# The update bias of a graph layer, from a bias matmul to a fixed row of the one-hot matmul

**Profiler page.** One profiled execution on the slowest core, in us unless ns is written; L12 is line 12 of the kernel. 1 busy time (PEld: TensorE's weight loads), 2 busy tenths in 40 slices (PEclk: granted clock), 3 DMA queues, 4 the chain that ended last, 5 costly groups with the idle time before them and its releaser, 6 DMA issues.

```text
span 626.6 us, 19668 instructions
## 1 busy us (share of the span) xinstructions
PE 563.5 (90%) x4796; PEld 541.1 (86%) x4796; DVE 529.8 (85%) x2428; ACT 535.7 (85%) x2500; POOL 387.1 (62%) x396
## 2 busy tenths in 40 slices
PE   1364799999999999999999999999999999999771
PEld 0343799999999999999999999999999999999761
DVE  3980158989989899998989989899899999989986
ACT  0021499999999999999999999999999999999883
POOL 1877777777777777777776767677676776300000
PEclk9976799999999999999999999999999999999996
DMA  4213577887878888787887877878787787756642
GB/s 112 64 48 88 136 200 206 208 234 202 231 215 216 221 209 225 204 221 217 217 230 189 226 213 208 230 195 221 210 214 219 204 229 197 208 156 171 182 117 67
DMA packets 199095, 118.44 MB, mean 189 GB/s; under 512 B 15053, under 2 KB 192662, under 8 KB 198934
## 3 DMA queue, kind: packets, MB, share of 16 engines
q1 hardware_dynamic: 184822, 91.95, 52.2%
q0 software_dynamic: 12544, 25.72, 17.2%
q10 hardware_dynamic: 1696, 0.40, 0.3%
HBM read 79.04 MB, written 38.97 MB: 188 GB/s over the span
## 4 chain that ended last, share of the span: by engine, by line
PE 87%; DVE 5%; ACT 5%; issue 2%; DMA 1%; SPq 0%; DVEq 0%; ACTq 0%
PE ps_u L761 14%; PE ps_u L763 13%; PE ps_z L742 9%; PE ps_z L729 7%; PE ps_z L727 7%; PE ps_t L778 7%; PE ps_x L750 6%; PE ps_h L785 6%; PE ps_u L703 3%; PE ps_xs L710 3%; PE ps_xs L736 3%; PE ps_xd L710 3%; PE ps_z L703 2%; DMA halo_i<-in_dst 1%; ACT squares L555 1%
## 5 line engine op out<-in xcount | busy, mean ns | idle before, releaser
L466 POOL DMA_INDIRECT pair_rows<-in_x,gather_idx x392 | 386.9, 987 | 151.5 <-issue 112.9
L761 PE MATMUL ps_u<-u_x_gate,xT 128*128 128x129 f32 x784 | 151.7, 275 | 0.0
L763 PE MATMUL ps_u<-window,onehot 128*128 128x128 f32 x784 | 151.2, 274 | 0.0
L761 PEld LDWEIGHTS ps_u<-u_x_gate,xT 128*128 128x128 f32 x784 | 118.7, 191 | 1.6
L763 PEld LDWEIGHTS ps_u<-window,onehot 128*128 128x128 f32 x784 | 119.0, 192 | 0.0
L588 ACT ACTIVATE un<-ps_u,u_rstd 128x128 f32<-128x128 f32 x392 | 112.0, 372 | 3.2
L1100 DVE TENSOR_SCALAR out_rows<-y,y_small,y_rstd 128x128 f32<-128x128 f32 x392 | 110.5, 355 | 4.6 <-ACT y_rstd L611 4.6
L1048 DVE SCALAR_TENSOR_TENSOR y<-ps_h,gate_small,x_rows 128x128 f32<-128x128 f32 x392 | 109.8, 342 | 1.2 <-PE ps_h L785 1.2
L555 ACT ACTIVATE squares<-ps_u 128x128 f32<-128x128 f32 x392 | 105.7, 288 | 3.0 <-PE ps_u L763 2.9
L555 ACT ACTIVATION_READ_ACCUMULATOR squares<-ps_u 128x1 f32 x392 | 85.6, 219 | 0.0
L1055 DVE BATCH_NORM_STATS2 y_stats<-y 128x6 f32<-128x128 f32 x392 | 84.6, 278 | 0.0
(11 more groups left out here) (133 smaller groups left out, 1119.2 us busy)
## 6 DMA issues: line engine op xcount, KB each, us to landing
window<-rows_scratch SPq DMA_DIRECT2D x196, 129.0 KB
x_rows<-in_x SPq DMA_DIRECT2D x98, 256.0 KB
out<-out_rows SPq DMA_DIRECT2D x98, 256.0 KB
rows_scratch<-msg_rows SPq DMA_DIRECT2D x49, 258.0 KB, 3.1
pair_rows<-in_x,gather_idx POOLq DMA_INDIRECT x392
const_in<-in_constants SPq DMA_DIRECT2D x1, 1037.0 KB, 5.1
rows_scratch<-pad_rows SPq DMA_DIRECT2D x5, 64.5 KB, 2.7
weights<-in_L_gnn_msg_w ACTq DMA_DIRECT2D x1, 128.0 KB, 5.3
```

Source lines behind the costliest of these rows:

```text
L466: return nc.gpsimd.indirect_dma_start(rows[:, j * P:(j + 1) * P], None, x, bass.IndirectOffsetOnAxis(ap=offsets, axis=0))
L761: nc.tensor.matmul(u_tile(j, ROW), tile(xT[b], j), u_x_gate[:], start=False, stop=False, skip_group_check=True)
L763: last = nc.tensor.matmul(u_tile(j, P), tile(onehot[b], j), window[slot][:, j * ROW:j * ROW + P], start=False, stop=True, skip_group_check ...
```

**Starting point.**

| | us |
|---|---|
| median of 3 runs | 628.59 (627.44 to 630.83) |
| the profiled execution | 628.39 |
| its span, first to last instruction | 626.6 |
| busy in the span: PE, ACT, DVE, POOL | 563.5, 535.7, 529.8, 387.1 |
| TensorE weight loads | 541.1 |
| mean granted TensorE clock | 0.971 of full speed |

**Task.**

```
em       = relu(layer_norm(concat(x[src], x[dst]) @ msg_w + msg_b) * msg_g + msg_beta) * edge_weight
messages = segment_sum(em, dst) / (count + 1e-8), zero where no edge ends
gate     = sigmoid(x @ gate_w + gate_b)
h        = relu(layer_norm(concat(x, messages) @ upd_w + upd_b) * upd_g + upd_beta)
out      = layer_norm(x + gate * h + (1 - gate) * x)
```

**Patch.** The 128 rows of a window buffer are split: 16 fixed rows (partitions 0 to 15, FIXED) that no DMA writes, and 112 rows (partitions 16 to 127) that the window DMAs load. The fixed rows are written once in the set-up, for each of the four window buffers: zeros, and in row 0 the centred update bias, four times (once for each tile). Row 0 carries in its node column the number 2^60 (ALWAYS), and row 0 of the numbers that the one-hot compares with holds 2^60 too, so row 0 of every one-hot is all ones and the one-hot matmul adds the bias to every node. The bias matmuls of the update go away (L703 of `update`; those of `message` stay), and the first matmul of each tile now starts the sum. The gate's bias goes into the exponential's bias operand. The check of the windows asks for 112 rows instead of 128; for the reference's edges the longest reach from a window's start to the last edge of its tile is 102 rows. One base number a block replaces one a tile (`block_base`), so the constants lose 294 columns; they gain 128, since the numbers 0 to 127 (`iota_row`) now stand apart from the places that the one-hot compares with. The slow path adds the bias by itself.

```diff
@@ setup of tiles and constants
+ALWAYS = float(1 << 60)
+FIXED = 16
-        msg_bias, upd_bias = sb("msg_bias", [P, T, P], BF16), sb("upd_bias", [P, 2, ROW], BF16)
+        msg_bias = sb("msg_bias", [P, T, P], BF16)
+        gate_bias = sb("gate_bias", [P, 1])
-        bias_left = sb("bias_left", [P, 3, 2, ROW])
-        bias_part = sb("bias_part", [P, 3, 2, ROW], BF16)
-        bias_sum = sb("bias_sum", [P, 3, 2, ROW])
+        upd_bias = sb("upd_bias", [P, P])
+        bias_left = sb("bias_left", [P, 3, P])
+        bias_part = sb("bias_part", [P, 3, P], BF16)
+        bias_sum = sb("bias_sum", [P, 3, P])
...
             def load_window(k, b, at):
                 slot = 2 * (k.c % 2) + b
                 for i in range(2):
-                    sp.dma_start(window[slot][:].rearrange("p (a i h) -> p i a h", i=2, h=ROW)[:, i],
+                    sp.dma_start(window[slot][FIXED:P, :].rearrange("p (a i h) -> p i a h", i=2, h=ROW)[:, i],
                                  rows_dram[bass.ds(at + i * HALF, 2 * P), :].rearrange(
-                                     "(a p) h -> p a h", p=P)).then_inc(win_loaded[slot], 16)
+                                     "(a p) h -> p a h", p=P)[0:P - FIXED]).then_inc(win_loaded[slot], 16)
...
                 nc.scalar.activation(gate_exp[b][:].rearrange("p (a t) -> p a t", a=2).unsqueeze(3), u_gates,
-                                     ACT.Exp, scale=-1.0).then_inc(gate_exp_ready, 1)
+                                     ACT.Exp, bias=gate_bias[:], scale=-1.0).then_inc(gate_exp_ready, 1)
...
                 wait(pe, un_ready, k.at(4, 2 * b - 1 + a))
-                bias(ps_u[:, a * 512:a * 512 + 2 * ROW], upd_bias)
                 for j in (2 * a, 2 * a + 1):
-                    nc.tensor.matmul(u_tile(j, ROW), tile(xT[b], j), u_x_gate[:], start=False, stop=False,
+                    nc.tensor.matmul(u_tile(j, ROW), tile(xT[b], j), u_x_gate[:], start=True, stop=False,
                                      skip_group_check=True)
...
-            v.memset(bias_in[:, 0, P:ROW], 0.0)
+            for s in range(4):
+                last = v.memset(window[s][0:FIXED, :], 0.0)
+            link(last)
+            for s in range(4):
+                v.memset(window[s][0:1, :].rearrange("p (j h) -> p j h", h=ROW)[:, :, P:ROW], ALWAYS)
...
-            for i in range(2):
-                v.tensor_scalar(bias_left[:, 0, i, 0:P], bias_in[:, i, 0:P], bias_mean[:, i:i + 1], None, ALU.add)
-            v.tensor_copy(bias_left[:, 0, :, P:ROW], bias_in[:, :, P:ROW])
+            v.tensor_scalar(gate_bias[:], gate_b_in[:], -1.0, None, ALU.mult)
+            v.tensor_scalar(bias_left[:, 0], bias_in[:, 0], bias_mean[:, 0:1], None, ALU.add)
+            link(v.tensor_scalar(upd_bias[:], bias_in[:, 1], bias_mean[:, 1:2], None, ALU.add))
+            for s in range(4):
+                v.tensor_copy(window[s][0:1, :].rearrange("p (j h) -> p j h", h=ROW)[:, :, 0:P],
+                              upd_bias[0:1].unsqueeze(1).to_broadcast([1, T, P]))
...
-            for j in range(T):
-                v.tensor_copy(msg_bias[:, j], bias_sum[:, 2, 0, 0:P])
-            for j in range(2):
-                last = v.tensor_copy(upd_bias[:, j], bias_sum[:, 2, 1])
-            last.then_inc(params_ready, 1)
+            v.tensor_copy(msg_bias[:], bias_sum[:, 2].unsqueeze(1).to_broadcast([P, T, P])).then_inc(params_ready, 1)
...
-                link(v.tensor_scalar(ends[:], ends[:], float(P), block_start[:], ALU.subtract, ALU.is_gt))
+                link(v.tensor_scalar(ends[:], ends[:], float(P - FIXED), block_start[:], ALU.subtract, ALU.is_gt))
...
-                                       tile_base[:, bass.ds(k.at(2 * T, b * T), 1)], tiles(iota_block),
+                                       block_base[:, bass.ds(k.at(2, b), 1)], tiles(iota_block),
...
-    places = np.arange(T * P, dtype=np.float32)
+    places = np.repeat(np.arange(T * P, dtype=np.float32)[None, :], P, 0)
+    places[0] = ALWAYS
```

More of the change, by code:

```diff
@@ L51, in const_columns @@
 def const_columns(wt):
-    sizes = [P, T * P, 2 * T * P, 2 * T, 2, wt, 3, 1, T]
+    sizes = [P, P, T * P, 2 * T * P, 2 * T, 2, wt // T, 3, 1, T]
     return [sum(sizes[:i]) for i in range(len(sizes) + 1)]
@@ L77, in gnn_kernel @@
     MSG0 = PAD0 + -(-SPAN // P) * P
-    C_IDENT, C_IOTA, C_BOUND, C_BOUNDC, C_TBASE, C_TILE, C_PART, C_LIMIT, C_WIN, C_END = const_columns(WT)
+    C_IDENT, C_IOTA, C_PLACE, C_BOUND, C_BOUNDC, C_TBASE, C_BASE, C_PART, C_LIMIT, C_WIN, C_END = const_columns(WT)
     with ExitStack() as ctx:
@@ L96, in gnn_kernel @@
         iota_row = const_in[:, C_IOTA:C_IOTA + P]
-        iota_block = const_in[:, C_IOTA:C_IOTA + BN]
-        tile_base = const_in[:, C_TILE:C_TILE + WT]
+        iota_block = const_in[:, C_PLACE:C_PLACE + BN]
+        block_base = const_in[:, C_BASE:C_BASE + NB]
         ones = sb("ones", [P, P])
@@ L173, in gnn_kernel @@
         w_mean = sb("w_mean", [P, 4])
-        bias_in = sb("bias_in", [P, 2, ROW])
+        bias_in = sb("bias_in", [P, 2, P])
         bias_mean = sb("bias_mean", [P, 2])
-        bias_left = sb("bias_left", [P, 3, 2, ROW])
-        bias_part = sb("bias_part", [P, 3, 2, ROW], BF16)
-        bias_sum = sb("bias_sum", [P, 3, 2, ROW])
+        upd_bias = sb("upd_bias", [P, P])
+        bias_left = sb("bias_left", [P, 3, P])
+        bias_part = sb("bias_part", [P, 3, P], BF16)
+        bias_sum = sb("bias_sum", [P, 3, P])
+        gate_b_in = sb("gate_b_in", [P, 1])
         halo_i = sb("halo_i", [P, 2, P + 2 * REACH], I32)
@@ L509, in _ @@
                     act.dma_start(columns[:, i:i + 1], v.rearrange("(h a) -> h a", a=1)).then_inc(loaded, 16)
-                act.dma_start(bias_in[:, 1, P:ROW],
+                act.dma_start(gate_b_in[:],
                               gate_b.rearrange("(h a) -> h a", a=1).to_broadcast([P, 1])).then_inc(loaded, 16)
                 for i, v in enumerate((msg_b, upd_b)):
-                    act.dma_start(bias_in[:, i, 0:P], v.rearrange("(a h) -> a h", a=1).to_broadcast([P, P])).then_inc(
+                    act.dma_start(bias_in[:, i, :], v.rearrange("(a h) -> a h", a=1).to_broadcast([P, P])).then_inc(
                         loaded, 16)
@@ L906, in _ @@
             dve.wait_ge(consts_loaded, 16)
-            v.tensor_reduce(bias_mean[:], bias_in[:, :, 0:P], AX.X, ALU.add)
+            v.tensor_reduce(bias_mean[:], bias_in[:], AX.X, ALU.add)
             link(v.tensor_reduce(w_mean[:], weights[:], AX.X, ALU.add))
@@ L1135, in sum_by_node @@
                 for j in range(T):
+                    last = v.tensor_scalar(iota_block[0:1, j * P:(j + 1) * P], iota_row[0:1, :], float(j * P), None,
+                                           ALU.add)
+                link(last)
+                for j in range(T):
                     v.tensor_scalar(block_nodes[:, j * P:(j + 1) * P], iota_row, float(j * P), None, ALU.add)
@@ L1159, in sum_by_node @@
                         sums_read, 1)
+                    dve.wait_ge(sums_read, q + 2)
+                    v.tensor_tensor(r[:, :, 0:P], r[:, :, 0:P], upd_bias[:].unsqueeze(1).to_broadcast([P, T, P]),
+                                    ALU.add)
                     v.tensor_copy(r[:, :, P:ROW], node_col[:].unsqueeze(2)).then_inc(sums_ready, 1)
@@ L1194, in constants @@
     c[:, at[0]:at[1]] = np.eye(P)
-    c[:, at[1]:at[2]] = places[None, :]
-    c[:, at[2]:at[3]] = by_tile.reshape(1, -1)
-    c[:, at[3]:at[4]] = by_tile.T
-    c[:, at[4]] = rows * P
-    c[:, at[4] + 1] = (rows + P) * P
-    c[:, at[5]:at[6]] = firsts[None, :]
-    c[:, at[6]:at[7]] = np.eye(P)[:, :3]
-    c[:, at[7]] = limit
-    c[:, at[8]:at[9]] = HALF * np.arange(T)[None, :]
+    c[:, at[1]:at[2]] = rows[None, :]
+    c[:, at[2]:at[3]] = places
+    c[:, at[3]:at[4]] = by_tile.reshape(1, -1)
+    c[:, at[4]:at[5]] = by_tile.T
+    c[:, at[5]] = rows * P
+    c[:, at[5] + 1] = (rows + P) * P
+    c[:, at[6]:at[7]] = firsts[None, ::T]
+    c[:, at[7]:at[8]] = np.eye(P)[:, :3]
+    c[:, at[8]] = limit
+    c[:, at[9]:at[10]] = HALF * np.arange(T)[None, :]
     return c
```

**Estimate beforehand.** TensorE was taken as the steady part's bound, ScalarE 11.57 us behind. 628.39 - 17.6 (steady part) - 0.9 (last blocks) + 0.4 (set-up) = 610.3 us profiled, 610.5 for the median; range 606.5 to 617.0.

**Effect.** The kernel now needs 1.5% less time.

The changed kernel takes 619.12 us in the median of four runs (617.63 to 621.29), the kernel before 629.71 in the runs beside it (627.44 to 630.89). The ratio is 0.9845, with a 95% interval of 0.9822 to 0.9868. The forecast was 610.5 us, its range 606.5 to 617.0: the gain has the sign that was forecast and little more than half of its size, and the time lies outside the range. The profiled execution took 617.63 us, its span is 615.8.

The account below looks back on a forecast made before the run.

Parts of the forecast that it names:

- The removed matmuls: Steady part: four bias matmuls of 0.11 us a step go, TensorE alone comes down to 10.66 us, 19.8 us in all.
- Can ScalarE follow?: Steady part: ScalarE's waits for TensorE, 0.39 us a step, go; its list of 10.71 us sets the pace, gaining 17.6 us.
- Parts without a price: Gate exponential's bias column, one-hot, base columns and windows of 112 rows: each counted as costing or gaining nothing.
- The last blocks: From 582 us on: six bias matmuls on the chain go, saving 0.7 to 1.6 us, taken as 0.9.
- The set-up: Before the first windows: four VectorE copies added, six casts replaced by one, net -0.2 to +1.7 us, taken as +0.4.
- No change: Rival, steady part: ScalarE is the bound already and its late starts only echo its own lateness; 628.1 us, 5%.
- The forecast's other bound: Steady part: if only ScalarE's idle 11.57 us can go, the gain is 11.6 us instead of 17.6.
- Late windows: Rival, steady part: window loads land 0.2 us later than reckoned, steps take 10.9 us, 9.0 us come back; 619.5 us, 9%.
- Few DMA engines: Rival, window loads: 112-row loads run on few DMA engines, with four landing 2.4 us later; about 700 us, 3%.
- the slow path: Rival: a tile reaches beyond 112 rows and the slow path's f32 matmuls run, 17 ms; 1%.

Follow-up runs that it names:

- e1: The changed kernel with the gate's exponential taken without its bias column (gate's bias left out): 617.44 us, ratio 0.9809.
- e6: The changed kernel with u_ln of a pair's first block issued ahead of its gates' exponential on ScalarE: 616.79 us, ratio 0.9791.
- e14: e3 with VectorE's main loop begun elsewhere, so its branch stands ahead of msg_rows: 613.47 us, ratio 0.9748.
- e12: The changed kernel with VectorE's main loop begun elsewhere, so its branch stands ahead of msg_rows: 619.16 us, ratio 0.9834.
- e13: The changed kernel with u_ln ahead of the gates' exponential (e6) and VectorE's branch ahead of msg_rows (e12): 615.15 us, ratio 0.9772.
- e15: e13 with SyncE issuing a pair's window loads ahead of the second result's store: 612.55 us, ratio 0.9741.
- e4: The kernel before with a column of zeros as bias of the gate's exponential and nothing else: 630.62 us, ratio 1.0014.
- e5: The kernel before without a step's four bias matmuls, with a zero bias column in the gate's exponential, windows of 128 rows: 619.84 us, ratio 0.9860.
- e3: The kernel before without the update's bias matmuls, nothing in their place (update and gate bias left out): 616.02 us, ratio 0.9788.
- e16: The changed kernel with VectorE's main loop unrolled by 4 steps instead of 2: 620.26 us, ratio 0.9851.
- e8: The changed kernel with VectorE's main loop unrolled by 8 steps instead of 2: 637.22 us.
- e9: e3 with VectorE's main loop unrolled by 8 steps: 636.29 us.
- e10: The changed kernel with VectorE's loop unrolled by 8 and u_ln issued ahead of the gates' exponential on ScalarE: 636.65 us.

**Why the prediction was wrong in size and right in direction.**

*The removed matmuls.* Right in the mechanism: ScalarE sets the pace of the short step now, as the forecast had it. It is busy 98.5% of the time, and an edit on ScalarE alone shortens that step (10.78 to 10.72 in e1 and e6). The long step is not ScalarE's: e1 and e6 leave it at 10.91, where VectorE's branch sets it (10.76 in e14, with the branch moved). The shares of the chain don't tell this: in e12, whose steps have the mean length of the changed kernel's, the page gives ScalarE 60% and TensorE 15%.

*Can ScalarE follow?* This step failed, with 17.6 us forecast and 9.8 measured. The waits that it counted did go: on the mean of the steps between 100 and 560 us `z_rstd` to `hT` fell from 0.29 to 0.12 us and the accumulator read to `emT` from 0.29 to 0.14, 0.33 together, of the 0.39 forecast, and another 0.05 ahead of the squares behind `y_rstd`. The false sentence is "ScalarE's own list is then 11.10 - 0.39 = 10.71 us", which takes ScalarE's list for fixed and everything else for far behind. ScalarE's starts over the last 20 regular steps account for the whole difference between 11.09 us before and 10.84 now. Where the time from one start to the next has shrunk, at `hT` and `emT` above all, 0.43 us came back, somewhat more than the 0.39 forecast. But ScalarE's list has become 0.18 us longer: 0.11 by the column, and 0.07 from `u_ln` to `u_rstd`. VectorE's branch is hardly in this sum, because the column covers it; it keeps the step long as soon as the column goes. Against the forecast's step, three things took part of the gain back. The 46 steps are 0.176 us longer than 11.084 - 0.39 = 10.694, 8.1 us in all:

- 4.8 us: column and branch, which cover each other (10.845 in the changed kernel, 10.74 in e14; 46 x 0.105). e13 and e15 come to 10.72 with the column still there, but with the swap's shorter list.
- 1.2 us: single long steps (46 x (10.870 - 10.845)). Most coincide with late windows: VectorE waits 0.66 us for one at 116 us, 0.78 at 171.
- 2.1 us: what is left, 46 x (10.74 - 10.694). ScalarE's list itself has become longer also without the column: from `u_ln` to `u_rstd`, which needs its result, it is 0.32 us on the mean instead of 0.26, in e14 as in the changed kernel. Its durations grow along a row of instructions without a wait: the first accumulator read behind `hT` lasts 0.20 us and the fourth 0.23 in the fence above, and `u_ln` 0.31. I read this as starts that run ahead of ends, until an instruction that needs a result pays for it; no run tested it, and the cause of these 2.1 us stays open.

*Parts without a price.* The column at nothing was wrong. The argument was that `emT` has a column too. The group of the exponential says what it costs on 4 columns of PSUM, before

```profile
L571 ACT ACTIVATE gate_exp<-ps_u 128x4 f32<-128x4 f32 x98 | 17.7, 180 | 0.0
```

and after:

```profile
L576 ACT ACTIVATE gate_exp<-ps_u,gate_bias 128x4 f32<-128x4 f32 x98 | 30.0, 306 | 0.0
```

In e1, the same kernel without the column, the mean is 208 ns. From its start to that of `u_ln` the column adds 0.09 us on the mean (0.065 to 0.158), once in a step; the second exponential of a step stands between `u_ln` and `u_rstd` and adds 0.02. I should have named what hides it, as in e4, and asked what is left when that cover, TensorE, goes. The 112 rows at nothing were right (e5).

*The last blocks*: 0.6 us instead of 0.9. *The set-up*: 0.2 us lost on VectorE instead of 0.4. Its rows answer to the earlier trace rows:

```profile
11.73 0.29 DVE L902 CAST src_f<-src_i 128x256 f32<-128x256 int32 x1 [6.84 <-DMA halo_i<-in_dst]
...
15.80 1.56 DVE L924 COPY window<-upd_bias 1x512 f32<-1x512 f32 x4
...
20.86 0.43 DVE L939 CAST msg_bias<-bias_sum 128x512 bf16<-128x512 f32 x1
...
21.27 0.49 DVE L945 COPY sel_rhs<-halo 128x256 f32<-128x256 f32 x1
```

The four copies took 1.56 us, not 1.1, and the cast 0.43, not 0.3. `sel_rhs` comes only 0.18 later than before, and the keys 0.20: the narrower parts, counted as nothing, paid for the rest. The steady part began 0.4 us earlier all the same; that is less than this start differs between executions.

*The rivals.* No change: shown wrong. The forecast's other bound, ScalarE's 11.57 us of idle time, was nearer to the 9.8 than the forecast was. That was luck in part: the idle time bounds nothing here, since the 46 steps lost less in the changed kernel (9.8) and more in e14 (12.7) and e15 (14.6). The Trainium skill (Perfetto Trace Analysis, Identifying the Most-Contended Engine) pointed to ScalarE by weight loads, and after the change the trace agrees, with 492.70 us of ScalarE against 475.04 of weight loads. For the kernel before the runs decide otherwise: more work on ScalarE cost nothing (e4), and less on TensorE gave 13 us (e3). Late windows: true in five steps of the changed kernel, for 3.4 us of waits. The kernels with shorter steps have more of them (5.3 us in e3 to 9.0 in e13), but e16, with steps like the changed kernel's, has 7.4 as well. Few DMA engines and the slow path: nothing of either shows.

**What to carry to other kernels.**

When a bound engine is relieved, ask of every engine within a few per cent of it what it does once in an iteration that the old bound hid: a branch, a bias operand, a load that lands just in time. Such covers can lie over one another, and then taking away one alone shows little; try them together. Waits seen at an engine's starts say what a faster neighbour gives back, not what the step becomes: add up what the engine's own list gains by the same change, too. Here 0.43 us a step came back and 0.18 us of list were added.

**What was not expected of the hardware.**

- A [128, 1] bias column makes an exponential on 128x4 of PSUM last 306 ns on the mean instead of 208 (changed kernel against e1; 309 instead of 211 in e5 against e3), while in the kernel before, with TensorE as the bound, a column cost nothing (e4).
- At its branch back VectorE issues nothing for 0.30 to 0.39 us with a loop of two or four steps, for 3.4 to 4.7 us with eight (e8, e9, e10).
- ScalarE starts `un` 0.24 and 0.31 us after `u_rstd` in turn (437.05 and 447.88 in the fence of the changed kernel), and so in e1, e3, e12 and e14, and in the kernel before. It may be what is left of the two lengths in e12 and e14; but in e13 and e15 it is there too (0.25 and 0.33) with steps of one length. Its cause stays open.
